# Eight-core mixed block: turning and projection by image, weight splits and causal mask on GpSimd

### What is the reference?

```python
def reference(x, ...):
    # 1. group norm, shifted-window attention (8x8 windows, shift 4, 16 heads of 16), residual
    x = x + _L0_conv_ref(_gn(x), Wq, Wk, Wv, bv, Wo, bo, logit_scale, cpb_w1, cpb_b1, cpb_w2)
    t = _to_tokens(x)                                  # 256 tokens an image
    # 2. layer norm, causal attention (16 heads of 16), residual
    t = t + _L1_attn_ref(_ln_t(t), w_qkv, w_out)
    # 3. layer norm, 8 experts of 256x256, the best two by gate, residual
    t = t + _L1_ffn_ref(_ln_t(t), gate_w, gate_b, expert_w, expert_b)
    return _from_tokens(t, x)

# in _L1_attn_ref
    sim = jnp.einsum('bhid,bhjd->bhij', q * SCALE, k)
    sim = jnp.where(causal_mask, mask_value, sim)      # keys later than the query
    attn = jax.nn.softmax(sim, axis=-1)
    out = jnp.einsum('bhij,bhjd->bhid', attn, v)
    return out_with_heads_joined @ w_out
```

### What does the change do?

1. WOt, L1t, LOt and E1a turn, split and hand over two tiles (one image) at a time. WOt's reordering from windows to image order moves to the copy behind Wv and to the turning product. WOp and LOp multiply, add and take the layer norm's sums image by image.
2. P1's remainders stay on VectorE; those of all other weight chunks are formed on GpSimd.
3. The 16 mask products ahead of every S phase's scores go. Behind each exponential GpSimd multiplies the bits of the two diagonal 128x128 blocks of each head, as int32, by a 0/1 triangle, and V waits for that.
4. The Newton step of the inverse root has three operations in place of four.
5. The orders of all engines and the FILL counts are new (50 such products become 40).

```diff
 # gpsimd
+            def split_weights(n, done):
+                k, (a, b) = W_CHUNKS[n]
+                pool.wait_ge(w_high, n + 1)
+                for c in range(a, b, D):
+                    if c == W_LQK:
+                        pool.tensor_scalar(raw[k][:, c:c + D], raw[k][:, c:c + D], DH ** -0.5, None, ALU.mult).then_inc(q_scaled, 1)
+                        pool.wait_ge(q_scaled, k + 1)
+                    o = pool.tensor_tensor(w_l[:, k, c:c + D], raw[k][:, c:c + D], w_h[:, k, c:c + D].bitcast(F32), ALU.subtract)
+                o.then_inc(done, 1)
...
+                if phase[0] == "S":
+                    pool.wait_ge(later_loaded, 16 * LATER)
+                    for s in range(2):
+                        b, c = BUF[phase, i, s]
+                        wait(pool, free[b], c + 1)
+                        diagonals = ring_l[:, 2 * (int(phase[2]) % 2) + s].bitcast(I32).rearrange("p h (g q) -> p h g q", q=P)[:, :, 0:3:2, :]
+                        pool.tensor_tensor(diagonals, diagonals, cut[:].unsqueeze(1).unsqueeze(1).to_broadcast([P, 2, 2, P]),
+                                           ALU.mult).then_inc(S["l_cut"], 1)
 # scalar; L1t, LOt and E1a alike
                 if phase == "WOt":
                     b, c = BUF["WOt", i, 0]
-                    wait(act, full[b], c + 1)
-                    for src, dst in image_order(pb[b], s_h[i]):
-                        o = act.activation(dst, src, ACT.Copy)
-                    o.then_inc(S["c_oh"], 1)
+                    for img in range(2):
+                        if img == 0:
+                            wait(act, S["turn_half"], at("turn_half", "WOt", i, 1))
+                        else:
+                            wait(act, full[b], c + 1)
+                        own = slice(256 * img, 256 * img + 256)
+                        act.activation(s_h[i][:, :, own], pb[b][:, 512 * img:512 * img + 512].rearrange("p (c t) -> p c t", c=CT), ACT.Copy).then_inc(S["c_oh"], 1)
 # vector; L1t, LOt, E1a and WOt
+            def low_half(phase, i, high, high_done, low, low_done):
+                b, c = BUF[phase, i, 0]
+                for img in range(2):
+                    own = slice(256 * img, 256 * img + 256)
+                    wait(v, S[high_done], at(high_done, phase, i, img + 1))
+                    v.tensor_tensor(low[:, :, own], pb[b][:, 512 * img:512 * img + 512].rearrange("p (c t) -> p c t", c=CT),
+                                    high[:, :, own].bitcast(F32), ALU.subtract).then_inc(free[b] if img else S[low_done], 1)
...
                 if phase in ("LOp", "WOp"):
-                    wait(v, full[b], c + 1)
-                    v.tensor_tensor(res[i][:], pb[b][:].rearrange("p (t d) -> p t d", t=NT), res[i][:], ALU.add).then_inc(free[b], 1)
+                    for img in range(2):
...
+                        own = slice(2 * img, 2 * img + 2)
+                        v.tensor_tensor(res[i][:, own], pb[b][:, 512 * img:512 * img + 512].rearrange("p (t d) -> p t d", t=2), res[i][:, own],
+                                        ALU.add).then_inc(free[b] if img else v_step, 1)
...
+                        for t in (2 * img, 2 * img + 1):
+                            v.bn_stats(st6[i][:, t, :], res[i][:, t, :]).then_inc(v_step, 1)
 # tensor, S and V
-                    for c in range(4):
-                        for j in range(4):
-                            own = slice(32 * j, 32 * j + 32)
-                            diagonals = bank[j][32 * c:32 * c + 32].rearrange("p (g q) -> p g q", q=P)[:, 0:3:2, :]
-                            pe.matmul(diagonals, identb[own, own], causal_k[own, c].unsqueeze(1).to_broadcast([32, 2, P]),
-                                      start=True, stop=False, tile_position=(32 * j, 32 * c), skip_group_check=True)
...
-                        pe.matmul(bank[j], pick[rows, m, :], neg[i][rows, blk, :], start=False, stop=False, skip_group_check=True)
+                        pe.matmul(bank[j], pick[rows, m, :], neg[i][rows, blk, :], start=True, stop=False, skip_group_check=True)
...
-                    for s in range(2):
-                        b, c = BUF[f"S{blk + 1}{m}", i, s]
-                        wait(pe, free[b], c + 1)
+                    wait(pe, S["l_cut"], at("l_cut", f"S{blk + 1}{m}", i, 2))
```

More of the change, by code:

```diff
@@ L30 @@
 BF16 = mybir.dt.bfloat16
+I32 = mybir.dt.int32
 ALU = mybir.AluOpType
@@ L85 @@
 "tensor": """
[L86 to L90, removed]
@@ L91 @@
-        LOt.0 LM1r.1 LM2b.1 LM2c.1 LOp.0 S10.1 LM2r.1 S11.1 S12.1 V10.1 V11.1 E1a.0 S13.1 V12.1 E1b.0 S20.1 E1c.0 V13.1
-        S21.1 S22.1 V20.1 V21.1 X0.0 S23.1 V22.1 E2t.0 LT1.1 V23.1 E2s.0 LT2.1 X1.0 LOt.1 X2.0 LOp.1 X3.0 X4.0 X5.0
-        E1a.1 X6.0 E1b.1 E1c.1 X0.1 X7.0 E2t.1 X1.1 E2s.1 X2.1 X3.1 X4.1 X5.1 X6.1 X7.1
+        G2a.0 T1.0 G2b.0 G2a.1 G2b.1 T2.0 G3a.0 G3b.0 G3c.0 G3d.0 G3a.1 G3b.1 G3c.1 T3.0 G4q.0 G4k.0 T4.0 G3d.1 M0.0
+        M1.0 M2.0 M3.0 T6.0 Mr.0 Ws0.0 Ws1.0 Ws2.0 Wv0.0 Wv1.0 Ws3.0 G4q.1 G4k.1 Wv2.0 Wt0.0 Wt1.0 M0.1 Wv3.0 M1.1 Wt2.0
@@ new lines @@
+        Wt3.0 M2.1 M3.1 WOt.0 Mr.1 WOp.0 Ws0.1 Ws1.1 Ws2.1 Wv0.1 Wv1.1 Ws3.1 Wt0.1 L1t.0 Wt1.1 L2.0 LM1a.0 Wv2.1 LM1b.0
+        Wv3.1 Wt2.1 Wt3.1 LM1c.0 WOt.1 LM2a.0 LM1r.0 WOp.1 S10.0 LM2b.0 S11.0 S12.0 V10.0 V11.0 L1t.1 S13.0 V12.0 LM2c.0
+        L2.1 LM1a.1 V13.0 LM2r.0 LM1b.1 S20.0 S21.0 LM1c.1 V20.0 S22.0 V21.0 S23.0 LM1r.1 LT1.0 V22.0 LM2a.1 V23.0
+        LM2b.1 S10.1 LT2.0 S11.1 LM2c.1 LOt.0 S12.1 V10.1 V11.1 LOp.0 S13.1 LM2r.1 V12.1 S20.1 E1a.0 V13.1 S21.1 E1b.0
+        V20.1 S22.1 E1c.0 V21.1 S23.1 X0.0 V22.1 E2t.0 LT1.1 V23.1 E2s.0 LT2.1 X1.0 LOt.1 LOp.1 X2.0 X3.0 E1a.1 X4.0
@@ L94 @@
+        E1b.1 X5.0 E1c.1 X6.0 X7.0 E2t.1 X0.1 X1.1 E2s.1 X2.1 X3.1 X4.1 X5.1 X6.1 X7.1
     """,
     "scalar": """
[L96 to L99, removed]
@@ L100 @@
-        Q1b.1 S21.1 S22.1 S23.1 E2t.0 Q2a.1 Q2b.1 LOt.1 E1n.1 E1a.1 E1b.1 E1c.1 E2t.1
+        P1.0 G2b.0 T2.0 G2b.1 G3a.0 G3b.0 G3c.0 P2.0 G3d.0 G3n.0 G3a.1 T2x.0 G3b.1 G3c.1 G4q.0 G4k.0 G3d.1 Mr.0 Ws0.0
+        Ws1.0 G3n.1 Wv0.0 Ws2.0 Wv1.0 Ws3.0 G4q.1 G4k.1 Wv2.0 Wv3.0 WOt.0 P3.0 Mr.1 Ws0.1 Ws1.1 Ws2.1 L1n.0 Wv0.1 Wv1.1
+        Ws3.1 L1t.0 P4.0 L2.0 Wv2.1 Wv3.1 WOt.1 LM1r.0 S10.0 S11.0 L1n.1 S12.0 L1t.1 S13.0 L2.1 Q1a.0 Q1b.0 LM2r.0 S20.0
+        S21.0 S22.0 S23.0 LM1r.1 Q2a.0 Q2b.0 S10.1 S11.1 LOt.0 S12.1 S13.1 LM2r.1 E1n.0 Q1a.1 S20.1 E1a.0 Q1b.1 S21.1
@@ L101 @@
+        E1b.0 S22.1 E1c.0 S23.1 E2t.0 Q2a.1 Q2b.1 LOt.1 E1n.1 E1a.1 E1b.1 E1c.1 E2t.1
     """,
     "vector": """
[L103 to L106, removed]
@@ L107 @@
-        LT2y.0 LM2a.1 LOt.0 LM2b.1 LM2c.1 LOp.0 E1n.0 E1a.0 E1c.0 X0.0 E2l.0 LT1y.1 E2y.0 LT2y.1 X1.0 LOt.1 X2.0 LOp.1
-        E1n.1 X3.0 X4.0 E1a.1 X5.0 X6.0 E1c.1 X0.1 X7.0 E2l.1 E2y.1 X1.1 X2.1 X3.1 X4.1 X5.1 X6.1 X7.1
+        G1.0 P1.0 G2a.0 G1.1 G2b.0 G2a.1 T1.0 G3x.0 G2b.1 G3x.1 T0.0 G3a.0 T2.0 G3b.0 G3c.0 G3d.0 G3s.0 G3n.0 G3a.1 T3.0
+        G4b.0 G3b.1 G3c.1 T4.0 M0.0 M1.0 M2.0 M3.0 T5.0 G3d.1 G3s.1 Ws0.0 Ws1.0 G3n.1 Ws2.0 G4b.1 Ws3.0 Wt0.0 Wt1.0 M0.1
+        M1.1 Wt2.0 Wt3.0 M2.1 M3.1 WOt.0 WOp.0 Ws0.1 Ws1.1 L1n.0 L1t.0 Wt0.1 Ws2.1 Ws3.1 Wt1.1 L2.0 LM1a.0 LM1b.0 Wt2.1
@@ L109 @@
+        Wt3.1 LM1c.0 WOt.1 LM2a.0 WOp.1 LM2b.0 L1n.1 L1t.1 LM2c.0 L2.1 LM1a.1 LM1b.1 LM1c.1 LT1y.0 LM2a.1 LM2b.1 LT2y.0
+        LM2c.1 LOt.0 LOp.0 E1n.0 E1a.0 E1c.0 X0.0 E2l.0 LT1y.1 E2y.0 LT2y.1 X1.0 LOt.1 LOp.1 E1n.1 X2.0 E1a.1 X3.0 X4.0
+        X5.0 E1c.1 X6.0 X7.0 X0.1 E2l.1 E2y.1 X1.1 X2.1 X3.1 X4.1 X5.1 X6.1 X7.1
     """,
     "gpsimd": """
-        P3.0 E0.0
+        P2.0 P3.0 P4.0 P5.0 E0.0 S10.0 S11.0 S12.0 S13.0 S20.0 S21.0 S22.0 S23.0 S10.1 S11.1 S12.1 S13.1 S20.1 S21.1
+        S22.1 S23.1
@@ L164 @@
     "k_half": dict(G4k=1), "v_half": dict(L2=1), "t_half": dict(LT1=1, LT2=1),
+    "turn_half": dict(WOt=1, L1t=1, LOt=1, E1a=1), "p_half": dict(WOp=1, LOp=1),
     "gn_mean": dict(G1=4), "gn_dev": dict(G2a=1), "gn_seed": dict(G2b=1), "gn_scale": dict(G2b=1),
@@ L172 @@
     "q_short": dict(G4q=1), "k_short": dict(G4b=2), "q_masked": dict(G4b=1),
-    "c_prob": dict(Ws0=2, Ws1=2, Ws2=2, Ws3=2), "c_oh": dict(WOt=1),
-    "l_var": dict(L1n=1), "l_seed": dict(L1n=1), "l_norm": dict(L1n=4), "l_xh": dict(L1t=1),
+    "c_prob": dict(Ws0=2, Ws1=2, Ws2=2, Ws3=2), "c_oh": dict(WOt=2), "c_ol": dict(WOt=1),
+    "l_var": dict(L1n=4), "l_seed": dict(L1n=1), "l_norm": dict(L1n=4), "l_xh": dict(L1t=2), "l_xl": dict(L1t=1),
     "l_short": dict(L2=1), "l_masked": dict(L2=1), "l_keys": dict(L2=1),
-    "l_av": {f"V{blk}{m}": 1 for blk in (1, 2) for m in range(3)}, "l_oh": dict(LOt=1),
-    "e_var": dict(E1n=1), "e_seed": dict(E1n=1), "e_norm": dict(E1n=4), "e_xh": dict(E1a=1),
+    "l_cut": {f"S{blk}{m}": 2 for blk in (1, 2) for m in range(4)},
+    "l_av": {f"V{blk}{m}": 1 for blk in (1, 2) for m in range(3)}, "l_oh": dict(LOt=2), "l_ol": dict(LOt=1),
+    "e_var": dict(E1n=4), "e_seed": dict(E1n=1), "e_norm": dict(E1n=4), "e_xh": dict(E1a=2), "e_xl": dict(E1a=1),
```

(159 more changed lines are left out.)

53 lines of the change are left out of this document (28 added, 25 removed).

### Where does the old version spend its time?

How to read it: one execution, slowest core, us unless ns; L and a number is a source line. 1 busy time by engine, 2 the same in 40 slices (tenths; PEclk the granted TensorE clock), 3 DMA queues, 4 the chain that set the end, 5 groups by cost and what they waited for, 6 DMA issues and landing times.

```text
span 250.3 us, 7668 instructions; the slowest of 8 cores (245.0 to 250.3 us)
## 1 busy us (share of the span) xinstructions
PE 209.6 (84%) x3374; PEld 158.7 (63%) x3374; DVE 182.2 (73%) x409; ACT 102.7 (41%) x210; POOL 4.8 (2%) x14
## 2 busy tenths in 40 slices
PE   0039999958989778988798988878999999989994
PEld 0026887836775557854585875455567788677883
DVE  7468988958678584579864984798253868987884
ACT  2227988035733276723229545225774110110000
POOL 5000000000000000100000000000000000000000
PEclk9999999985599997999889999999999999999999
DMA  6989200050000000000000000000000000000010
GB/s 121 278 142 381 62 1 3 3 159 16 3 5 3 4 3 3 0 3 5 0 3 3 4 0 3 3 3 4 3 3 0 3 21 0 24 21 21 21 46 21
DMA packets 6257, 8.74 MB, mean 35 GB/s; under 512 B 1492, under 2 KB 4944, under 8 KB 5968
## 3 DMA queue, kind: packets, MB, share of 16 engines
q1 hardware_dynamic: 5488, 7.80, 11.0%
q10 hardware_dynamic: 576, 0.43, 0.7%
q0 software_dynamic: 160, 0.02, 0.1%
HBM read 7.20 MB, written 1.05 MB: 33 GB/s over the span
## 4 chain that ended last, share of the span: by engine, by line
PE 64%; DVE 18%; issue 6%; ACT 4%; SPq 4%; DMA 2%; DVEq 0%; ACTq 0%
PE p L1022 33%; DVE lm L946 5%; PE p L1060 4%; PE p L1437 3%; PE p L1038 3%; DVE res L723 3%; SPq L374 3%; PE p L1419 3%; PE p L1369 2%; DMA w_raw<-in_w_all 2%; PE p L1353 2%; PE p L1382 2%; PE p L1449 2%; ACT split_buf L592 2%; PE p L1404 1%
## 5 line engine op out<-in xcount | busy, mean ns | idle before, releaser
L723 DVE SCALAR_TENSOR_TENSOR res<-p,gates,res 128x256 f32<-128x256 f32 x64 | 30.5, 483 | 7.1 <-PE p L1022 4.5
L592 ACT ACTIVATE split_buf<-p 128x768 f32<-128x768 f32 x32 | 24.2, 807 | 26.3 <-PE p L1419 22.5
L946 DVE TENSOR_REDUCE lm<-p 128x4 bf16<-128x1024 f32 (+1 forms) x24 | 27.9, 1217 | 8.0 <-PE p L1265 8.0
L1022 PE MATMUL p<-w_h,s_h 128*128 128x256 f32 (+1 forms) x80 | 25.9, 324 | 0.7 <-DVE lm L946 0.5
L1022 PE MATMUL p<-w_h 128*128 128x512 f32 x64 | 25.5, 399 | 0.0
L1022 PE MATMUL p<-w_l,s_h 128*128 128x256 f32 (+1 forms) x80 | 25.3, 317 | 0.0
L1022 PE MATMUL p<-w_h,s_l 128*128 128x256 f32 (+1 forms) x80 | 25.2, 315 | 0.0
L1022 PE MATMUL p<-w_h,w_l 128*128 128x512 f32 x64 | 25.0, 390 | 0.0
L1022 PE MATMUL p<-w_l,w_h 128*128 128x512 f32 x64 | 25.0, 390 | 0.0
L1022 PEld LDWEIGHTS p<-w_h,s_h 128*128 128x128 f32 x80 | 16.2, 203 | 3.0 <-issue 1.0
L1022 PEld LDWEIGHTS p<-w_l,s_h 128*128 128x128 f32 x80 | 16.2, 203 | 1.0
(11 more groups left out here) (206 smaller groups left out, 405.1 us busy)
## 6 DMA issues: line engine op xcount, KB each, us to landing
w_raw<-in_w_all SPq DMA_DIRECT2D x2, 1024.0 KB, 12.3
w_raw<-in_w_all SPq DMA_DIRECT2D x2, 512.0 KB, 8.7
res<-in_x_nat SPq DMA_DIRECT2D x2, 512.0 KB, 7.0
out<-res SPq DMA_DIRECT2D x8, 128.0 KB, 1.7
w_raw<-in_w_all SPq DMA_DIRECT2D x2, 384.0 KB, 8.7
ring<-in_x_chan SPq DMA_DIRECT2D x1, 512.0 KB, 10.3
ow<-in_x_chan SPq DMA_DIRECT2D x1, 256.0 KB, 3.6
ow<-in_x_chan ACTq DMA_DIRECT2D x1, 256.0 KB, 8.5
```

Of the source, the lines that this page charges most:

```text
L592: act.activation(ring_l[:, 2 * (m % 2) + s], pb[b][:].rearrange("p (h c) -> p h c", h=2)[:, :, 0:384], ACT.Exp).then_inc(free[b], 1)
L723: v.scalar_tensor_tensor(res[i][:, t, :], pb[b][:, D * k:D * k + D], gates[i][:, 4, t, e:e + 1], res[i][:, t, :], ALU.mult, ALU.add).then_ ...
L946: v.tensor_reduce(dst, src, AX.X, ALU.max).then_inc(free[b], 1)
L1022: o = pe.matmul(dst, lhs[a](k), rhs[b](k), start=first and n == 0, stop=n == len(terms) - 1, skip_group_check=not first)
```

### How fast was the old version?

| | |
|---|---|
| time, median of 2 runs | 250.51 us (249.27 to 251.75) |
| the profiled execution: its time, its span on the slowest core | 252.11 us, 250.3 us |
| busy: PE, PEld, DVE, ACT, POOL | 209.6, 158.7, 182.2, 102.7, 4.8 us |
| mean granted TensorE clock of that core | 0.958 |
| the chain that ended last, by engine | PE 64%, DVE 18%, issue 6%, ACT 4%, SPq 4%, DMA 2% |

### What was predicted before the run?

TensorE was taken to bound the kernel, its products busy 209.6 of 250.3 us. Gains of 16 us less 8 us of V's waits for GpSimd gave net 8 us: 242.5 us, range 235 to 251 us.

### Faster or slower?

The edit cost 3.6% of the run time.

The changed kernel is slower: 1.0359 times the kernel before (95% interval 1.0298 to 1.0421), so about 260 us against 250.8. The executions behind the ratio took 258.3 to 261.2 us.

A forecast was written before the change was run, and what follows sets the result against it.

The forecast's parts named there:

- the gains that I had put on hand-over and norm: Image-wise handovers and shorter Newton step: 4.5 us before the projection, 4.5 us behind WOp, 2 us at LOt and E1a.
- the mask: Causal stages: 5 us saved on TensorE's mask products, against 8 us of V waiting for GpSimd.
- GpSimd takes about 1.25 us a product and keeps up on average: Between exponential and V: 512 elements take 1.25 us, 2.5 us a phase, 40 us within some 62 us of causal stages.
- V waiting half a microsecond in each of 16 phases: Causal stages: with two places for weights, V waits now and then for GpSimd, 8 us in all.
- The strongest way to the other side: Causal attention: GpSimd slows to 4 ns an element, 66 us in all, time about 257 us; slower by over 2%: 0.12.
- three pieces of 1.6 us: Before the projection: about 1.6 us earlier for each pair, as much again from ScalarE's copies for one; put at 4.5 us.
- The mask products save 5 us: Causal stages, where TensorE hardly rests: mask products are busy 5.3 us, and 5 us was counted as saved.
- The weight splits count nothing: Weight splits leave VectorE, mostly where it has slack; no gain was counted for them.

### Why was the prediction wrong?

The main cause of the measured slowdown is that GpSimd's product behind each exponential, 32 times 1.29 us, holds VectorE up. Running the same products on a tile that nobody reads, with the mask products back on TensorE, cost 9.8 us of die span (247.8 to 257.6 us). Cutting the product from 512 elements to 4 in the changed kernel gave 9.7 us back (254.4 to 244.7). Whether the products of weights and values wait for it makes no visible difference in the new orders: taking the mask products away and adding the wait gains 3.1 us where GpSimd's work is short or absent (247.8 to 244.7) and 3.2 us where it is long (257.6 to 254.4). In the old orders, with nothing but the mask changed, that wait came on top and the kernel was 1.0865 times the one before. The change in its parts: 246.8 (before) + 1.0 (all parts but the mask) - 3.1 (mask products away, hand-over by a short GpSimd step) + 9.7 (length of GpSimd's product) = 254.4 us. These are differences between one kernel and the next, so they add up by construction.

The prediction had the kernel 8 us faster; its die span is 7.6 us longer. Of these 15.6 us the gains that I had put on hand-over and norm account for 12.0 (11 us faster forecast, 1.0 slower measured, with orders and weight splits in it) and the mask for 3.6 (3 us slower forecast, 6.6 measured).

Point by point:

- *GpSimd takes about 1.25 us a product and keeps up on average.* Right: 1.29 us, and in the changed order V waited for it only 1.4 us (core 0) to 2.7 us (cores 3 and 7).
- *Its price is V waiting half a microsecond in each of 16 phases, 8 us.* The size is near (9.7) by luck: no row stood behind the half microsecond, and the mechanism is wrong. I looked for who waits for GpSimd's result and not for who runs beside it. VectorE's operations that read two operands from SBUF, and its float32 scaling from SBUF to SBUF, run one to each GpSimd operation: comparisons of the gate 0.43 to 1.4 us, an operation on four elements 0.16 to 1.2, the norm's three scalings 1.2 to 3.1. Operations that read PSUM and the norm's sums keep their time. The shorter Newton step was lost in this: one of its operations alone took up to 1.2 us. The Trainium skill, page "SBUF — State Buffer", section "SBUF: two separate sides", says that VectorE and GpSimd share one pair of ports as an exclusive lock, which whoever starts first holds for its whole instruction; VectorE takes it in a two-port mode, or with two inputs in SBUF against a GpSimd operation that reads SBUF. The trace agrees: comparisons of 0.43 us with two inputs in SBUF took 1.4 us beside products of 1.29, and the reductions out of PSUM kept their 1218 ns.
- *The strongest way to the other side: GpSimd itself slows to 4 ns an element beside VectorE, and the time is 257 us.* That number is near the measured one (about 260 us) by luck. The two engines did get in each other's way, but the other way round: GpSimd's mean was 1292 ns, 2.5 ns an element, and VectorE was the one that slowed.
- *The image-wise hand-over and the shorter norm give 11 us.* This is the step that failed most (and three pieces of 1.6 us are 4.8, not the 4.5 that I put down for the turning ahead of the first projection, WOt). All parts but the mask together measured 1.0 us slower (ratio 1.0041), and they hold the weight splits' relief as well. The pieces did shrink on the chain: the second pair's WOt remainder from 2.26 to 1.21 us. But the chain before held that remainder only once, at 118.67 us for the second pair, and I counted it for both; and I added gains of single hand-overs as if nothing took them back. With the mask products back (core 5, span 245.7) the second pair's WOp products start at 116.4 us, before (core 0, span 245.8) at 119.6; the last expert products start at 226.1 and 226.2 us. Three microseconds were won in the middle and were gone by the end, in orders that place the first pair's LOp at 166.7 in place of 161.5. For the first pair nothing was won at all: WOp at 80.2 against 79.1. What part the new orders and what part the beginning lost by itself stays open.
- *The mask products save 5 us.* 3.1 us, with the hand-over through a short GpSimd step in it.
- *The weight splits count nothing.* Mis-sized, as far as the runs show: put back on VectorE in the new orders, at the places that I chose, they cost 7.9 us. Their counterpart is that, on GpSimd, they hold VectorE up too (window probabilities 686 to 855 ns, 16 times, 2.7 us of busy time).
- TensorE's clock goes with the loss. Its granted clock on core 0, 115 to 135 and 175 to 195 us, is first shown for the kernel with the mask products back, then for the changed one:

```profile
115.00:135.00 20.00, 17.34 (x332) 12.12 (x331) 15.80 (x31) 8.92 (x15) 0.00 (x0) 1.00 0.01 2
...
175.00:195.00 20.00, 19.04 (x272) 13.13 (x265) 12.14 (x35) 10.75 (x18) 0.00 (x0) 1.00 0.01 2
```

```profile
115.00:135.00 20.00, 17.92 (x233) 12.40 (x234) 15.12 (x29) 8.02 (x13) 10.02 (x8) 0.83 0.01 2
...
175.00:195.00 20.00, 15.41 (x163) 9.32 (x159) 11.83 (x22) 8.65 (x13) 11.15 (x9) 0.83 0.00 1
```

The columns are PE, PEld, DVE, ACT and POOL busy with counts, then the granted clock. The full clock (2.4 GHz) fell to a mean of 0.83 in both stretches, so part of each ran at 1.2 GHz; in the second PE's busy time is 15.4 of 20 us, as it waited for the norm and the gate. The kernel with GpSimd's products on a spare tile shows 0.83 and 0.91 there. The second stretch is the sound one: there all eight cores have 1.00 in the kernel before and with the mask products back, and 0.91 or less in the changed kernel, while in the first most cores of the kernel before have 0.91 too. It fits this that TensorE's busy time didn't fall with the mask products: with the same 3108 instructions, core 0 is busy 206.5 us in the changed kernel and 202.7 us with the product of four elements. That the clock falls because of these pauses fits the second stretch on every core, but was not tested by itself.

### What carries over to other kernels?

Before work moves to GpSimd, list what VectorE runs in the same microseconds: every operation with two SBUF operands, and a float32 scaling from SBUF to SBUF, may wait for a whole GpSimd instruction, however small it is itself, and short serial steps (norm, gate) suffer most. The norm's sums, float32 in SBUF too, did not wait (415 to 419 ns). Moving work to an idle engine is judged by its neighbours and not only by who waits for its result; running it on a spare tile measures the first without the second. And gains read from single waits should not be summed over a reordered kernel without asking what each start that comes earlier runs into.

### What did the runs show of the hardware?

- VectorE operations of 128x4 elements took up to 1.2 us in place of 0.16 beside GpSimd's 1.29 us products, and 0.16 in the kernel whose GpSimd products take 0.21 us: the wait goes by the length of GpSimd's instruction, not by VectorE's.
- The hold-up works both ways, but unevenly: a pair of GpSimd products took 2.93 us in place of 2.51 where a VectorE comparison of 0.41 us began with it.
- GpSimd's int32 product of 512 elements a partition with a repeated 128x128 operand takes 1292 ns, of 4 elements 213 ns; its float32 subtraction of 256 elements 844 ns.
